# Attention in one layer on eight cores: the sums over V turned in 32 by 32 blocks by VectorE instead of whole by TensorE

## The chip, the cores and the metric

The kernel runs on all 8 cores of one Trainium2 chip, four on each of two dies. The cores do not speak to each other: two batches of 1024 rows are shared by four cores each, and a core computes 256 query rows of its batch against all 1024 keys. The time is device microseconds of the slowest core, as the median of the runs shown. A profile is one execution; its page is that of its slowest core, core 2.

## The reference, cut to what matters

```python
xn = _layernorm(x, axis=-1)                      # x: (2, 1024, 128) fp32
Q, K, V = (heads(W) for W in (WQ, WK, WV))       # of xn; 16 heads of 8
score = einsum('bhqd,bhkd->bhqk', Q, K) / sqrt(8) + mask    # causal
score = exp(score - max(score, axis=-1))
score = score / sum(score, axis=-1)
out = einsum('bhqk,bhkd->bhqd', score, V) ... reshape(B, S, 128)
x + out @ WO + fp8_gemm(xn, kernel) + bias       # the dense part in fp8, scaled
```

The kernel divides by the sum of exponentials after the product with V: V has a column of ones beside its 8 columns of a head, so a product gives the unnormalised sums and the divisor together.

## The kernel before

A core's work has two stages. In the first, up to about 22 us, the rows are normalised, turned and projected to Q and K, and each fp32 value of these is cut into three bf16 parts. The parts are then spread by DMA (`spread_queries`, `spread_keys`) to rows of `qt` and `kr`, so that one bf16 product adds six terms. SP issues most of these transfers, ScalarE some; each queue runs in order.

The second stage goes over four groups of four heads (`NG`, `J`). For a group there are ten products A (`max_scores`), scores only used for the row maxima: TensorE writes a PSUM bank of a ring of three, and VectorE's `take_max` frees it. When all ten are done, five small VectorE steps make the negative maxima in three bf16 parts. `turn_max` (T) turns them and, in the same bank, adds the queries by an identity product, and the result is copied to `qz`, by ScalarE for groups 0 to 2 and by VectorE for group 3. From `qz` come the real scores, in five steps a group (S): TensorE, then ScalarE's exponential (`exponentiate`), then the product with V (`values`, V), which adds up in one bank, `ps_out`. Scores of a step wait for the exponential two steps before, V for its own exponential. After a group's fifth V, ScalarE copies the sums to `raw` (`take_out`), which frees `ps_out` for the next group.

`raw` holds a head's 8 sums and its divisor on 9 of 32 partitions, with queries along the row. `turn_out` (O) turns it by TensorE in blocks of 128 by 128, VectorE inverts the divisors and writes the quotients to `att`. Behind the last group the chain goes on: `att` is turned again, ScalarE copies it, two products with WO follow, and VectorE adds x, dense part and bias to y.

TensorE's order is written out as a string, `ORDER`, one letter for each piece; the other engines take their pieces in the order in which it names them. D is the dense product, v and p are projections, x turns rows.

Of the kernel before, what the change touches and what calls it, by code (L numbers as in the profile page):

```python
# [18 lines left out]
fp32 = mybir.dt.float32  # L19
# [9 lines left out]
H = 16  # L29
# [106 lines left out]
def plan():  # L136

    names = {"T": "turn", "S": "scores", "V": "values", "O": "turn out", "D": "dense", "x": "turn x", "p": "project", "v": "project v"}
# [9 lines left out]
UNITS = [op for op in PLAN if op[0] in ("A", "turn", "turn out", "dense")]  # L148
# [5 lines left out]
def layer_kernel(nc, xk, xq, w_in, wf, s_in, s_k, bias, consts_in, bits_in, out):  # L154
    ctx = ExitStack()
    with ctx:
# [18 lines left out]
        w_sb = sb("w_sb", [128, 4, D], fp32)  # L175
# [14 lines left out]
        raw = sb("raw", [128, NG, SQ], fp32)  # L190
        sums_inverse = sb("sums_inverse", [128, NG, QT, J], fp32)
        att = sb("att", [128, QT, H, DK], fp32)
# [27 lines left out]
        ps_y, ps_attT = ps[:, 0:QT, 0:D], ps[:, QT:2 * QT, 0:128]  # L220
# [42 lines left out]
        out_free = sem("out_free")  # L263
        out_turned = sem("out_turned")
        sums_ready = sem("sums_ready")
        att_ready = sem("att_ready")
        att_turned = sem("att_turned")
# [147 lines left out]
        def _(act):  # L415
            load_x(act, 1, xk[0])
            for n in range(2):
                act.dma_start(w_sb[:, 2 * n:2 * n + 2, :], w_in[:, 2 * n:2 * n + 2, :]).then_inc(w_loaded[n], 16)
# [63 lines left out]
            def take_out(g):  # L482

                act.wait_ge(probs_free, NSTEP * (g + 1))
                if g < NG - 1:
                    act.activation(raw[:, g, :], ps_out, ACT.Copy).then_inc(out_free, 1)
                else:
                    for t in range(QT):
                        act.activation(raw[:, g, t * 128:(t + 1) * 128], ps_out[:, t * 128:(t + 1) * 128], ACT.Copy).then_inc(out_free, 1)
# [11 lines left out]
            for op in PLAN:  # L501
                if op[0] == "scores":
                    exponentiate(op[1])
                elif op[0] == "turn" and op[1] in TURN_ON_ACT:
                    u = UNIT_AT[op]
                    act.wait_ge(bank_ready, u + 1)
                    write_queries(op[1], lambda to, bank: act.activation(to, bank, ACT.Copy), ps_a[:, u % A_RING, :]  # L507
                                  ).then_inc(max_rows, 1)
                elif op[0] == "values" and op[1] % NSTEP == NSTEP - 1:
                    take_out(op[1] // NSTEP)  # L510
            for t in range(QT):
                act.wait_ge(att_turned, t + 1)
                act.activation(attT[:, t * 128:(t + 1) * 128], ps_attT[:, t, :], ACT.Copy).then_inc(attT_ready, 1)

        @block.vector
        def _(dve):
# [88 lines left out]

            steps_left = []
            for u, unit in enumerate(UNITS):
                g = unit[1]
# [5 lines left out]
                if unit[0] == "turn" and g in TURN_ON_ACT:  # L614
                    continue
                if unit == ("turn out", NG - 1):
                    continue
# [13 lines left out]
                elif unit[0] == "turn":  # L631
                    write_queries(g, dve.tensor_copy, bank).then_inc(max_rows, 1)
                elif unit[0] == "dense":
# [3 lines left out]
                else:  # L637

                    heads = bank[:, 0:SQ].rearrange("p (t j e) -> p t j e", t=QT, j=J)
                    dve.reciprocal(sums_inverse[:, g, :, :], heads[:, :, :, DK]).then_inc(sums_ready, 1)  # L640
                    dve.wait_ge(sums_ready, g + 1)
                    for t in range(QT):
                        last = dve.tensor_tensor(att[:, t, J * g:J * (g + 1), :], heads[:, t, :, 0:DK],
                                                 sums_inverse[:, g, t, :].unsqueeze(2).broadcast_to([128, J, DK]), ALU.mult)
                    last.then_inc(bank_free, 1)
                    if g == NG - 2:
                        dve.wait_ge(bias_added, 1)
                        dve.tensor_tensor(x_dense[:], xs[:, 0:QT, :], dense_bias[:], ALU.add).then_inc(x_added, 1)
            for t in range(QT):
                dve.wait_ge(out_turned, t + 1)  # L650
                heads = ps_a[:, (len(UNITS) - 1 + t) % A_RING, 0:128].rearrange("p (j e) -> p j e", j=J)
                dve.reciprocal(sums_inverse[:, NG - 1, t, :], heads[:, :, DK]).then_inc(sums_ready, 1)
                dve.wait_ge(sums_ready, NG + t)
                dve.tensor_tensor(att[:, t, J * (NG - 1):, :], heads[:, :, 0:DK],
                                  sums_inverse[:, NG - 1, t, :].unsqueeze(2).broadcast_to([128, J, DK]), ALU.mult).then_inc(att_ready, 1)
            dve.wait_ge(x_added, 1)
            for t in range(QT):
                dve.wait_ge(y_ready, t + 1)
                dve.tensor_tensor(y[:, t, :], ps_y[:, t, :], x_dense[:, t, :], ALU.add).then_inc(y_done, 1)

        @block.tensor
        def _(pe):
# [101 lines left out]
            def turn_max(g):  # L764
# [4 lines left out]
                for h in range(2):  # L769
# [5 lines left out]
                for s in range(NS):  # L775
                    for h in range(2):
# [3 lines left out]
                                         start=False, stop=(s == NS - 1), skip_group_check=True)  # L780
                last.then_inc(bank_ready, 1)

            def turn_out(g):

                u = UNIT_AT["turn out", g]
                wait_bank(u)
                if g == NG - 1:
                    wait_used(u + 1 - A_RING)
                    for t in range(QT):
                        pe.wait_ge(out_free, g + 1 + t)  # L790
                        pe.transpose(ps_a[:, (u + t) % A_RING, 0:128], raw[:, g, t * 128:(t + 1) * 128], const("eye")).then_inc(out_turned, 1)
                    return
                pe.wait_ge(out_free, g + 1)
                for t in range(QT):
                    last = pe.transpose(ps_a[:, u % A_RING, t * 128:(t + 1) * 128], raw[:, g, t * 128:(t + 1) * 128], const("eye"))  # L795
                last.then_inc(bank_ready, 1)
# [56 lines left out]
            for op in PLAN:  # L853
# [12 lines left out]
                elif op[0] == "turn out":  # L866
                    turn_out(op[1])
                elif op[0] == "scores":
                    scores(op[1])
                else:  # L870
# [4 lines left out]
            pe.wait_ge(probs_ready, NSTEP * NG)  # L875
            for t in range(QT):
                pe.wait_ge(att_ready, t + 1)
                pe.transpose(ps_attT[:, t, :], att[:, t, :, :].rearrange("p h d -> p (h d)"), const("eye")).then_inc(att_turned, 1)
            for t in range(QT):
                pe.wait_ge(attT_ready, t + 1)  # L880
                pe.matmul(ps_y[:, t, :], attT[:, t * 128:(t + 1) * 128], w_sb[:, 3, :], start=True, stop=True).then_inc(y_ready, 1)  # L881
# [66 lines left out]
```

## Time and profile before

| what | value |
|---|---|
| time of three runs | 60.79, 60.92 and 61.29 us, median 60.92 |
| the profiled execution's time | 61.01 us |
| its span | 59.5 us (cores from 58.6 to 59.5) |
| TensorE (PE) busy | 51.1 us, 86% |
| VectorE (DVE) busy | 38.4 us, 65% |
| ScalarE (ACT) busy | 32.6 us, 55% |
| GpSimd (POOL) busy | 28.6 us, 48% |
| exponentials | 20, 18.2 us |
| maxima over a bank (`take_max`) | 40, 24.1 us |
| granted TensorE clock, core 2 | 0.985 over the span, 1.00 in each window from 0 to 55 us |

The span goes from the first to the last instruction of a core; the time also counts what lies around it, 1.51 us in this execution. PEld is the load of weights, which overlaps with products. A name such as `SPq` is the queue or sequencer of an engine.

### The profile page before, as it was taken

Reading aid. Unit: us, or ns where it says so; the run is one execution under the profiler, and the core shown is the slowest. Engines: PE = TensorE matmul, PEld = TensorE weight load, DVE = VectorE, ACT = ScalarE, POOL = GpSimd, SP = SyncE. Lnnn points to the kernel's source line nnn. Section 1 sums busy time; section 2 is a strip of 40 time slices with the busy share of each in tenths; the row PEclk is TensorE's granted clock in tenths of the full one; section 3 lists DMA queues with packets and bytes.
Section 4 is the critical chain, followed back from the end, with each engine's and each line's share of the span. In section 5 each row is a group of like instructions: output and inputs, shape, how many; then the busy total and the mean of one; then the engine's idle time right before and its main releaser. Section 6 shows DMA issues by size and latency. Waiting matters only on the chain.

```text
span 59.5 us, 2454 instructions; the slowest of 8 cores (58.6 to 59.5 us)
## 1 busy us (share of the span) xinstructions
PE 51.1 (86%) x896; PEld 26.1 (44%) x896; DVE 38.4 (65%) x119; ACT 32.6 (55%) x50; POOL 28.6 (48%) x43
## 2 busy tenths in 40 slices
PE   0999888599998998989999899999979999993720
PEld 0333155232133766736455463465436555551410
DVE  1609595858929668799999499993955712612230
ACT  0090228646170943559944589486969469962300
POOL 4999130465707487778786888887000040000000
PEclk9999999999999999999999999999999999999985
DMA  0298632047572997000000000000000000000003
GB/s 0 52 288 101 213 63 52 4 98 185 140 203 61 248 256 154 0 11 0 0 11 0 6 0 11 0 0 11 0 0 11 0 0 6 11 0 0 0 0 88
DMA packets 4459, 3.40 MB, mean 57 GB/s; under 512 B 992, under 2 KB 4192, under 8 KB 4448
## 3 DMA queue, kind: packets, MB, share of 16 engines
q1 hardware_dynamic: 3008, 1.97, 13.5%
q10 hardware_dynamic: 1440, 1.28, 9.8%
q8 instruction: 7, 0.11, 0.9%
q14 instruction: 4, 0.03, 0.3%
HBM read 1.15 MB, written 0.13 MB: 22 GB/s over the span
## 4 chain that ended last, share of the span: by engine, by line
PE 53%; SPq 13%; DMA 11%; DVE 6%; issue 6%; ACT 5%; DVEq 0%; ACTq 0%
PE ps L838 17%; PE ps L817 11%; PE ps L751 10%; SPq L305 6%; SPq L299 6%; DMA kr<-parts 6%; DMA xs<-xq 5%; PE ps L759 2%; DVE stats L528 2%; DVE xn L290 2%; PE ps L697 2%; PE ps L771 2%; PE ps L795 2%; PE ps L826 2%; PE ps L881 1%
## 5 line engine op out<-in xcount | busy, mean ns | idle before, releaser
L584 DVE TENSOR_REDUCE half_max<-ps 128x1 f32<-128x512 f32 (+1 forms) x32 | 19.7, 651 | 4.8 <-PE ps L759 3.2
L496 ACT ACTIVATE probs<-ps 128x1024 f32<-128x1024 f32 (+1 forms) x20 | 18.2, 938 | 5.9 <-PE ps L826 5.8
L838 PE MATMUL ps<-probs,vr 128*32 128x256 f32 (+7 forms) x256 | 11.4, 293 | 0.1
L751 PE MATMUL ps<-kr,qt 64*32 64x512 bf16 (+3 forms) x144 | 8.0, 330 | 0.4 <-DMA kr<-parts 0.4
L751 PE MATMUL ps<-qk,q_first 64*32 64x512 f32 (+3 forms) x96 | 7.5, 490 | 0.9 <-DVE qk L563 0.7
L817 PE MATMUL ps<-qz,kr 64*128 64x256 bf16 (+7 forms) x128 | 7.4, 225 | 0.5 <-ACT qz L507 0.5
L666 PE MATMUL ps<-idle 128*128 128x512 bf16 x14 | 5.6, 581 | 1.6 <-DVE idle L517 1.6
L759 PE MATMUL ps<-bits 64*32 64x128 bf16 (+1 forms) x96 | 5.8, 234 | 0.3 <-issue 0.3
L838 PEld LDWEIGHTS ps<-probs,vr 128*32 128x32 f32 x256 | 4.8, 109 | 2.8 <-issue 1.4
L389 POOL TENSOR_TENSOR rest<-qk,parts 128x512 f32<-128x512 f32 (+1 forms) x3 | 3.0, 999 | 5.4 <-ACT parts L451 5.4
L817 PEld LDWEIGHTS ps<-qz,kr 64*128 64x128 bf16 x128 | 3.2, 94 | 5.2 <-issue 5.0
L580 DVE TENSOR_REDUCE half_max<-ps 128x2 f32<-128x256 f32 (+1 forms) x8 | 4.4, 555 | 1.2 <-PE ps L759 1.0
L751 PEld LDWEIGHTS ps<-kr,qt 64*32 64x32 bf16 x144 | 2.9, 89 | 3.9 <-issue 2.2
L826 PE MATMUL ps<-bits 64*128 64x128 bf16 (+1 forms) x40 | 4.2, 205 | 0.0
L751 PEld LDWEIGHTS ps<-qk,q_first 64*32 64x32 f32 x96 | 2.2, 105 | 4.2 <-issue 4.0
L666 PEld LDWEIGHTS ps<-idle 128*128 128x128 bf16 x14 | 1.9, 138 | 4.8 <-issue 4.8
L393 POOL TENSOR_TENSOR parts<-rest,parts 128x512 bf16<-128x512 f32 (+1 forms) x3 | 3.0, 994 | 1.9 <-ACT parts L451 1.9
L348 POOL MEMSET kr<- 128x4096 f32 x1 | 3.5, 3511 | 0.4 <-POOLq L885 0.4
L411 POOL TENSOR_TENSOR dense_bias<-dense,bias_sb 128x256 bf16<-128x256 bf16 x1 | 0.7, 667 | 5.9 <-DVE dense L635 5.9
L433 ACT ACTIVATE xnT<-ps 128x512 f32<-128x512 f32 (+1 forms) x3 | 1.6, 526 | 3.5 <-PE ps L676 3.5
L528 DVE BATCH_NORM_STATS2 stats<-xs 128x6 f32<-128x128 f32 x10 | 2.1, 276 | 1.8 <-DMA xs<-xq 1.8
L759 PEld LDWEIGHTS ps<-bits 64*32 64x32 bf16 x96 | 2.6, 92 | 1.3 <-issue 1.2
(89 smaller groups left out, 72.0 us busy)
## 6 DMA issues: line engine op xcount, KB each, us to landing
kr<-parts SPq DMA_DIRECT2D x8, 128.0 KB, 3.3
kr<-parts ACTq DMA_DIRECT2D x4, 128.0 KB, 3.3
xs<-xk ACTq DMA_DIRECT2D x1, 256.0 KB, 3.4
w_sb<-w_in ACTq DMA_DIRECT2D x2, 128.0 KB, 6.0
xs<-xk SPq DMA_DIRECT2D x1, 256.0 KB, 6.1
qt<-parts SPq DMA_DIRECT2D x4, 64.0 KB, 2.0
xs<-xq SPq DMA_DIRECT2D x1, 128.0 KB, 3.2
qt<-parts ACTq DMA_DIRECT2D x2, 64.0 KB, 3.1
```

Source lines behind the costliest of these rows:

```text
L299: eng.dma_start(qt[i:128:8, :, :].rearrange("p a t -> p (a t)"), parts[:, p, 0:SQ]).then_inc(q_loaded, 16)
L305: eng.dma_start(kr[i:128:8, n, :, :].rearrange("p a t -> p (a t)"), parts[:, p, CUTS[n + 1]]).then_inc(k_loaded[n], 16)
L348: pool.memset(kr[:].rearrange("p n a t -> p (n a t)").bitcast(fp32), BF16_ONES).then_inc(rows_set, 1)
L496: act.activation(probs[:, n % P_RING, :].rearrange("p (n c) -> p n c", n=J)[:, :, 0:used], ps_scores[:, n % S_RING, :, :].rearrange("p b ( ...
L580: return dve.tensor_reduce(flat[:, ends[0]:ends[1] + 1:ends[1] - ends[0]], bank[:, 0:2 * 128 * pieces[0][3]].rearrange("p (u k) -> p u k", ...
L584: last = dve.tensor_reduce(flat[:, at:at + 1], bank[:, col:col + 128 * tiles], AX.X, ALU.max, negate=True)
L666: pe.matmul(ps[:, 7, :], idle[:, 0:128], idle[:], start=True, stop=True)
L751: last = pe.matmul(bank[STRIP * n:STRIP * (n + 1), col:col + tiles * 128], queries, keys, start=(m == 0), stop=not masked and m == len(pie ...
L759: last = pe.matmul(diagonals if apart > 128 else diagonals.rearrange("p (u c) -> p u c", u=count), strip_eye[rows, 0:STRIP], mask[rows, :] ...
L817: pe.matmul(banks[:, h, at:at + width(t)], tile_keys(2 * g + a, t)[rows], qz[rows, 2 * g + a, STRIP * t:SQ], start=(at == 0), stop=False, ...
L826: last = pe.matmul(diagonals, mask[rows, :], strip_eye[rows, 0:2 * pieces * STRIP].rearrange("p (a u c) -> p a u c", a=2, u=pieces), start ...
L838: last = pe.matmul(ps_out[32 * j:32 * j + 32, STRIP * t:SQ], vr[:, t, VC * (J * g + j):VC * (J * g + j) + VW], probs[:, n % P_RING, at:at ...
```

## The change

`raw` is no longer turned by TensorE. VectorE's transposition takes blocks of 32 by 32 where they stand: one instruction turns a group's sums into `by_query` (`turn_out`), so that each block has queries on partitions, and heads' sums and divisor along the row. A reciprocal (`invert_sums`) and a product (`divide`) follow, and the quotients of all four groups are put side by side in `divided`. A second transposition (`turn_back`) then gives `attT` for the products with WO, whose rows are put in another order on the host (`wo_in`). In the last group VectorE reads `ps_out` itself, in two halves. The letter O is now the product with WO alone, F is a third of a group's steps on VectorE. The units O leave the ring of three banks.

In group 3 the queries are not added by TensorE but by VectorE as it takes the turned maxima out of PSUM. `ORDER` is another string. WO is loaded apart and last on SP's queue. The second part's keys of the first half are issued by ScalarE instead of SP, and some of the second half's the other way.

```diff
 ORDER = (
-    "AAxAApAAAAAAvAAAvTAASAASAASAASVAAVVAASVTVAASAASAASVAAVSAAVST"
-    "VVAASASAASVSVTSDVSVOVSSVOOSVSVVVO"
+    "AAxAApAAAAAAvAAAvTAASAASAASAAVSAAVVAAVTASAASVAASAASVAASVASTV"
+    "FAASASAAVVFSSVTSDVSVSVVFSFFSVFFFVSVFVVO"
 )
...
             spread_keys(sp, 0, 0)
-            spread_keys(sp, 1, 0)
             spread_queries(sp, 2)
             spread_keys(sp, 2, 0)
-            spread_keys(sp, 0, 1, [2])
+            spread_keys(sp, 0, 1, [1, 2])
+            spread_keys(sp, 1, 1, [4])
             spread_keys(sp, 2, 1)
+            sp.dma_start(wo_sb[:], wo_in).then_inc(wo_loaded, 16)
...
             cut_part(1, 1)
+            spread_keys(act, 1, 0)
             take_qk(2)
             cut_part(0, 2)
-            spread_keys(act, 0, 1, [0, 1])
+            spread_keys(act, 0, 1, [0])
             cut_part(1, 2)
             act.activation(warm[:], eps[:], ACT.Exp).then_inc(table_loaded, 1)
-            spread_keys(act, 1, 1)
+            spread_keys(act, 1, 1, [3])
...
-            for t in range(QT):
-                act.wait_ge(att_turned, t + 1)
-                act.activation(attT[:, t * 128:(t + 1) * 128], ps_attT[:, t, :], ACT.Copy).then_inc(attT_ready, 1)
...
+            def turn_out(g, tile=None):
+                at = part_of(tile)
+                if tile is None:
+                    dve.wait_ge(out_free, g + 1)
+                    source = raw[:, g, :]
+                else:
+                    dve.wait_ge(probs_free, NSTEP * NG)
+                    source = ps_out[:, 32 * at.start:32 * at.stop]
+                dve.transpose(by_query[:, g, at, :].rearrange("p s c -> p (s c)"), source).then_inc(out_turned, 1)
+
+            def invert_sums(g, tile=None):
+                at = part_of(tile)
+                dve.wait_ge(out_turned, g + 1 + (tile or 0))
+                dve.reciprocal(sums_inverse[:, g, at], by_query[:, g, at, DK]).then_inc(sums_ready, 1)
+
+            def divide(g, tile=None):
+                at = part_of(tile)
+                dve.wait_ge(sums_ready, g + 1 + (tile or 0))
+                dve.tensor_tensor(divided[:, at, g, :], by_query[:, g, at, 0:DK],
+                                  sums_inverse[:, g, at].unsqueeze(2).broadcast_to([128, at.stop - at.start, DK]), ALU.mult
+                                  ).then_inc(att_ready, 1)
+
+            def turn_back(tile):
+                at = part_of(tile)
+                dve.wait_ge(att_ready, NG + tile)
+                dve.transpose(attT[:, 32 * at.start:32 * at.stop], divided[:, at, :, :].rearrange("p s g d -> p (s g d)")
+                              ).then_inc(attT_ready, 1)
...
+            def add_queries(g, to, max_rows_of):
+                queries = qt[:, 2 * g:2 * g + 2, :].rearrange("p a (s r) -> p a s r", s=NS)
+                dve.wait_ge(q_loaded, 16 * TERMS)
+                return dve.tensor_tensor(to, max_rows_of, queries, ALU.add)
...
-                    write_queries(g, dve.tensor_copy, bank).then_inc(max_rows, 1)
+                    write_queries(g, partial(add_queries, g), bank).then_inc(max_rows, 1)
...
+            for take_part in (turn_out, invert_sums, divide):
+                for t in range(QT):
+                    take_part(NG - 1, t)
             for t in range(QT):
...
+                turn_back(t)
...
-                for h in range(2):
+                for h in range(2) if g in TURN_ON_ACT else ():
...
+            def output():
+
+                wait_bank(len(UNITS))
+                wait_bank(len(UNITS) + 1)
+                pe.wait_ge(wo_loaded, 16)
                 for t in range(QT):
+                    pe.wait_ge(attT_ready, t + 1)
+                    pe.matmul(ps_y[t], attT[:, t * 128:(t + 1) * 128], wo_sb[:], start=True, stop=True).then_inc(y_ready, 1)
```

TensorE from group 3's last maxima product (`ps<-kr,qt`, with its masks from `bits`) to the first scores of group 3 (`ps<-qz,kr 128x256`). A product `ps<-probs,vr` is a step of V. Before:

```order
L751 MATMUL ps<-kr,qt 32x256 x8
L759 MATMUL ps<-bits 32x2x128 x4
...
L838 MATMUL ps<-probs,vr 32x256 x4
...
L838 MATMUL ps<-probs,vr 32x32 x4
L838 MATMUL ps<-probs,vr 32x224 x4
L771 MATMUL ps<-qt,bits 64x512 x2
L779 MATMUL ps<-bits,max_parts 64x64 x16
...
L838 MATMUL ps<-probs,vr 32x64 x4
L838 MATMUL ps<-probs,vr 32x192 x4
L817 MATMUL ps<-qz,kr 128x256 x4
```

And now:

```order
L780 MATMUL ps<-kr,qt 32x256 x8
L788 MATMUL ps<-bits 32x2x128 x4
L861 MATMUL ps<-probs,vr 32x96 x4
L861 MATMUL ps<-probs,vr 32x160 x4
L861 MATMUL ps<-probs,vr 32x128 x4
...
L861 MATMUL ps<-probs,vr 32x256 x4
L808 MATMUL ps<-bits,max_parts 64x64 x16
...
L861 MATMUL ps<-probs,vr 32x32 x4
L861 MATMUL ps<-probs,vr 32x224 x4
L840 MATMUL ps<-qz,kr 128x256 x4
```

Group 1's last two steps of V (96 and 160 columns, then 128) have moved behind the maxima product, group 2's second step (32 and 224) behind the turn, and the identity product `ps<-qt,bits` is gone.

TensorE at the end, from the last scores. Before:

```order
L826 MATMUL ps<-bits 128x2x32 x2
L838 MATMUL ps<-probs,vr 32x64 x4
L838 MATMUL ps<-probs,vr 32x192 x4
L838 MATMUL ps<-probs,vr 32x96 x4
L838 MATMUL ps<-probs,vr 32x160 x4
L838 MATMUL ps<-probs,vr 32x128 x4
L791 MATMUL ps<-consts,raw 128x128 x2
L878 MATMUL ps<-consts,att 128x128 x2
L881 MATMUL ps<-w_sb,attT 128x128 x2
```

And now:

```order
L849 MATMUL ps<-bits 128x2x32 x2
L861 MATMUL ps<-probs,vr 32x64 x4
L861 MATMUL ps<-probs,vr 32x192 x4
L861 MATMUL ps<-probs,vr 32x96 x4
L861 MATMUL ps<-probs,vr 32x160 x4
L861 MATMUL ps<-probs,vr 32x128 x4
L819 MATMUL ps<-wo_sb,attT 128x128 x2
```

The two turns between the last V and the products with WO are gone.

VectorE from the copy of group 3's turned maxima (`qz<-ps`) to the end. Before:

```order
L314 CAST qz<-ps 128x512
L635 TENSOR_SCALAR dense<-ps,scale_both 128x256
L640 RECIPROCAL sums_inverse<-ps 128x8
L643 TENSOR_TENSOR att<-ps,sums_inverse 128x32 x2
...
L648 TENSOR_TENSOR x_dense<-xs,dense_bias 128x256
L652 RECIPROCAL sums_inverse<-ps 128x4
L654 TENSOR_TENSOR att<-ps,sums_inverse 128x32
...
L659 TENSOR_TENSOR y<-ps,x_dense 128x128 x2
```

And now:

```order
L641 TENSOR_TENSOR qz<-ps,qt 128x512
L675 TENSOR_SCALAR dense<-ps,scale_both 128x256
...
L679 TENSOR_TENSOR x_dense<-xs,dense_bias 128x256
L618 STREAM_TRANSPOSE by_query<-ps 128x128 x2
L623 RECIPROCAL sums_inverse<-by_query 128x4 x2
...
L635 STREAM_TRANSPOSE attT<-divided 128x128 x2
L688 TENSOR_TENSOR y<-ps,x_dense 128x128 x2
```

Between `dense` and `x_dense` stand the turns, reciprocals and quotients of groups 1 and 2; group 0's turn stands among group 3's maxima. The last group's steps come in pairs, one for each half of the queries.

## Rows read from the trace of the kernel before

**Rows 1.** List of cores: span, mean granted TensorE clock.
```profile
core 1: 59.2 us, clock 0.989
core 2: 59.5 us, clock 0.985
```

**Rows 2.** Timeline of PE, cores 2 and 1: start, us, operation [idle before <-releaser].
```profile
22.55 0.74 PE L751 MATMUL ps<-kr,qt 64*32 64x512 bf16 x12 [0.37 <-DMA kr<-parts]
...
22.82 0.61 PE L751 MATMUL ps<-kr,qt 64*32 64x512 bf16 x12
```

**Rows 3.** Windows of core 2: busy us of PE, PEld, DVE, ACT, POOL; clock; DMA.
```profile
35.00:40.00 5.00, 5.00 (x132) 2.51 (x124) 4.86 (x13) 3.91 (x5) 4.23 (x6) 1.00 0.02 3
...
45.00:50.00 5.00, 4.90 (x117) 2.88 (x118) 2.15 (x8) 3.67 (x6) 0.67 (x1) 1.00 0.02 3
```

**Rows 4.** Chain of waits, core 2, 43 to 53.7 us: start, us, what.
```profile
43.11 0.31 issue
...
45.04 0.58 PE ps L838 x16
45.62 0.34 PE ps L771 x2
...
47.28 0.40 PE ps L817 x4
...
48.28 0.37 PE ps L795 x2
...
50.41 0.59 PE ps L795 x4
...
52.20 1.45 PE ps L838 x40
```

**Rows 5.** The same chain from 53.7 us to its end.
```profile
54.56 0.20 DVE sums_inverse L652
...
54.85 0.20 DVE att L654
55.05 0.14 issue
...
56.01 0.86 PE ps L881 x4
...
56.96 0.29 DVE y L659
```

**Rows 6.** Groups by line and form (count, busy us, mean ns); second row from the timeline.
```profile
L643 DVE TENSOR_TENSOR att<-ps,sums_inverse 128x32 f32<-128x32 f32 x6 | 1.0, 188 | 0.5 <-issue 0.2
...
51.70 0.29 DVE L643 TENSOR_TENSOR att<-ps,sums_inverse 128x32 f32<-128x32 f32 x2
...
L659 DVE TENSOR_TENSOR y<-ps,x_dense 128x128 f32<-128x128 f32 x2 | 0.6, 292 | 1.2 <-PE ps L881 1.1
...
L290 POOL TENSOR_SCALAR xn<-xs,moments,rstd 128x128 f32<-128x128 f32 x1 | 0.8, 838 | 1.2 <-DVE rstd L540 1.2
...
L314 DVE CAST qz<-ps 128x512 bf16<-128x512 f32 x1 | 0.7, 693 | 0.7 <-PE ps L779 0.7
```

**Rows 7.** Timeline of DVE, core 2, 41 to 46 us.
```profile
41.30 1.62 DVE L584 TENSOR_REDUCE half_max<-ps 128x1 f32<-128x384 f32 x3 [0.97 <-PE ps L759]
...
45.44 0.20 DVE L603 TENSOR_TENSOR max_parts<-max_rest,max_parts 128x8 bf16<-128x8 f32 x1
```

**Rows 8.** Timeline of ACT, core 2, 49 to 53.1 us.
```profile
49.13 0.38 ACT L486 ACTIVATE raw<-ps 128x256 f32<-128x256 f32 x1 [0.25 <-PE ps L838]
49.56 3.48 ACT L496 ACTIVATE probs<-ps 128x1024 f32<-128x1024 f32 x4
```

**Rows 9.** Timelines of SP's and ScalarE's queues and of ACT, core 2, 12 to 17 us.
```profile
12.63 1.24 ACTq L299 DMA_DIRECT2D qt<-parts  x2
...
16.62 0.60 ACT L441 ACTIVATE qk<-ps 128x512 f32<-128x512 f32 x1 [1.55 <-PE ps L690]
...
16.90 1.78 SPq L299 DMA_DIRECT2D qt<-parts  x1
```

More of the change, by code:

```diff
@@ L136, in plan @@
 def plan():
-    names = {"T": "turn", "S": "scores", "V": "values", "O": "turn out", "D": "dense", "x": "turn x", "p": "project", "v": "project v"}
+    names = {"T": "turn", "S": "scores", "V": "values", "O": "output", "F": "finish", "D": "dense", "x": "turn x", "p": "project", "v": "project v"}
     count, ops = {}, []
@@ L147, with layer_kernel @@
 PLAN = plan()
-UNITS = [op for op in PLAN if op[0] in ("A", "turn", "turn out", "dense")]
+UNITS = [op for op in PLAN if op[0] in ("A", "turn", "dense")]
 UNIT_AT = {unit: u for u, unit in enumerate(UNITS)}
 FREED = [sum(unit[0] != "turn" for unit in UNITS[:u + 1]) for u in range(len(UNITS))]
-def layer_kernel(nc, xk, xq, w_in, wf, s_in, s_k, bias, consts_in, bits_in, out):
+def layer_kernel(nc, xk, xq, w_in, wo_in, wf, s_in, s_k, bias, consts_in, bits_in, out):
     ctx = ExitStack()
@@ L219, in layer_kernel @@
         Q_BANK, K_BANKS, K_HALF_BANK, V_BANKS = 3, [0, 1], 6, [7, 3]
-        ps_y, ps_attT = ps[:, 0:QT, 0:D], ps[:, QT:2 * QT, 0:128]
+        ps_y = [ps_a[:, (len(UNITS) + t) % A_RING, 0:D] for t in range(QT)]
         x_loaded = [sem(f"x_loaded{n}") for n in range(len(CHUNKS))]
@@ L416, in _ @@
             load_x(act, 1, xk[0])
-            for n in range(2):
-                act.dma_start(w_sb[:, 2 * n:2 * n + 2, :], w_in[:, 2 * n:2 * n + 2, :]).then_inc(w_loaded[n], 16)
+            act.dma_start(w_sb[:, 0:2, :], w_in[:, 0:2, :]).then_inc(w_loaded[0], 16)
+            act.dma_start(w_sb[:, 2:3, :], w_in[:, 2:3, :]).then_inc(w_loaded[1], 16)
             act.dma_start(bits[:], bits_in).then_inc(bits_loaded, 16)
@@ L508, in _ @@
                                   ).then_inc(max_rows, 1)
-                elif op[0] == "values" and op[1] % NSTEP == NSTEP - 1:
+                elif op[0] == "values" and op[1] % NSTEP == NSTEP - 1 and op[1] < NG * NSTEP - 1:
                     take_out(op[1] // NSTEP)
-            for t in range(QT):
-                act.wait_ge(att_turned, t + 1)
-                act.activation(attT[:, t * 128:(t + 1) * 128], ps_attT[:, t, :], ACT.Copy).then_inc(attT_ready, 1)
         @block.vector
@@ L609, in _ @@
+            steps_left = []
+            for unit in PLAN:
+                if unit[0] == "finish":
+                    g, third = divmod(unit[1], 3)
+                    (turn_out, invert_sums, divide)[third](g)
+                if unit not in UNIT_AT:
+                    continue
+                u, g = UNIT_AT[unit], unit[1]
                 bank = ps_a[:, u % A_RING, :]
@@ L631, in _ @@
                 elif unit[0] == "turn":
-                    write_queries(g, dve.tensor_copy, bank).then_inc(max_rows, 1)
-                elif unit[0] == "dense":
+                    write_queries(g, partial(add_queries, g), bank).then_inc(max_rows, 1)
+                else:
                     dve.tensor_scalar(dense[:], bank[:, 0:QT * D].rearrange("p (t d) -> p t d", t=QT), scale_both[:, 0:1], None,
                                       ALU.mult).then_inc(bank_free, 1)
[L637 to L648, printed above, removed]
-            for t in range(QT):
[L650 to L655, printed above, removed]
+            dve.wait_ge(bias_added, 1)
+            dve.tensor_tensor(x_dense[:], xs[:, 0:QT, :], dense_bias[:], ALU.add).then_inc(x_added, 1)
+            for take_part in (turn_out, invert_sums, divide):
+                for t in range(QT):
+                    take_part(NG - 1, t)
+            for t in range(QT):
+                turn_back(t)
             dve.wait_ge(x_added, 1)
@@ L779, in turn_max @@
                         last = pe.matmul(ps_a[half, u % A_RING, HALF * s:HALF * (s + 1)], max_parts[:, g, s, :], ident[:, source],
-                                         start=False, stop=(s == NS - 1), skip_group_check=True)
+                                         start=(g not in TURN_ON_ACT and s == 0), stop=(s == NS - 1), skip_group_check=True)
                 last.then_inc(bank_ready, 1)
[L783 to L793, printed above, removed]
+            def output():
+                wait_bank(len(UNITS))
+                wait_bank(len(UNITS) + 1)
+                pe.wait_ge(wo_loaded, 16)
                 for t in range(QT):
-                    last = pe.transpose(ps_a[:, u % A_RING, t * 128:(t + 1) * 128], raw[:, g, t * 128:(t + 1) * 128], const("eye"))
-                last.then_inc(bank_ready, 1)
+                    pe.wait_ge(attT_ready, t + 1)
+                    pe.matmul(ps_y[t], attT[:, t * 128:(t + 1) * 128], wo_sb[:], start=True, stop=True).then_inc(y_ready, 1)
             def scores(n):
@@ L865, in _ @@
                     dense_product()
-                elif op[0] == "turn out":
-                    turn_out(op[1])
+                elif op[0] == "output":
+                    output()
                 elif op[0] == "scores":
                     scores(op[1])
-                else:
+                elif op[0] == "values":
                     values(op[1])
[L875 to L881, printed above, removed]
 def build_program(inputs):
```

29 lines of the change are left out of this document (14 added, 15 removed).

## The prediction, made before the changed kernel ran

> **What bounds the kernel now.** The list of cores comes first, since the time is that of the slowest: core 2 has 59.5 us, and core 1 with 59.2 is close behind [rows 1]. Then TensorE's timeline where the first bf16 products with spread keys begin: core 2 waits 0.37 us there for a transfer, core 1 begins without a wait [rows 2]. From there the chain of waits stays on TensorE on both until the last product with V. So a transfer that lands earlier helps core 2 and not core 1. The windows say who is near a limit: from 35 to 40 us PE is busy all 5.00 us and VectorE 4.86; from 45 to 50 PE still has 4.90, VectorE only 2.15 [rows 3]. What is taken from TensorE after 45 us shortens the chain, and VectorE has room there for more. In the chain itself the last V ends at 52.20 + 1.45 = 53.65 [rows 4]. Behind it stand eight short steps in turn, on ACT, PE, DVE twice, PE, ACT, PE and DVE, until y ends at 56.96 + 0.29 = 57.25 [rows 5]: 3.60 us in which engines hardly overlap.
>
> **Taken from TensorE ahead of the last V.** Three pieces of the chain go: the two identity products ahead of group 3's maxima (0.34), the first turn-out (0.37) and the next two together (0.59) [rows 4], 1.30 us. All lie between 45.6 and 51.0, inside TensorE's unbroken chain. The queries are added by VectorE as it takes the turned maxima out of PSUM. That copy took 0.69 for 128x512 [rows 6]; an addition of this shape has a second operand from SBUF and I take the same. Meanwhile TensorE has scores 14, the dense product and one values step, as before, so a price of 0.69 stays covered; each 0.1 above it would show.
>
> Is what the chain then needs ready earlier too? Group 3's last maxima were complete at 45.44 + 0.20 = 45.64 [rows 7]. The new order puts two values steps that stood ahead of the last maxima product behind it (0.58 for a full one [rows 4], and by half its columns an estimated 0.29 for a group's last): the maxima can come 0.87 earlier. It puts one values step less ahead of the fourth turn, which can start 0.58 earlier, at 45.04. VectorE gets the first 32 by 32 turn (128x256, estimated 0.35) and a reciprocal (0.20) in between; it had a gap of 0.97 there [rows 7], which takes the turn, and the reciprocal stands ahead of the last step of the maxima. So they are ready at 45.64 - 0.87 + 0.20 = 44.97, just in time. ScalarE is late next. From score 15 on it has five exponentials (3.48 for four, so 4.35) and a copy of 0.38 [rows 8]; with 0.5 before the first and 0.45 from the last to the end of the last values step this is 5.7. TensorE's own work there is 53.65 - 47.28 = 6.37 [rows 4], less 0.96 of turn-outs, plus the values step of 0.58 that comes behind: 6.0. With under 0.3 us to spare on both sides I count 1.1 of the 1.30 and give 0.2 back to small waits.
>
> **The end.** ScalarE's copies go, the last turn-out, and TensorE's turns of the divided sums. In their place VectorE turns, inverts, divides and turns back, each in two halves. No row shows a 32 by 32 turn. The nearest is VectorE's addition of 128x128 out of PSUM, 0.292 [rows 6]; the bounds are a reciprocal's 0.20 [rows 5] below and GpSimd's 0.838 for 128x128 above [rows 6]. I take 0.29, as as many elements pass the same engine. Two independent products of 128x32 took 0.29 together at 0.188 each [rows 6]: the second begins 0.10 after the first, so neighbours overlap by 0.09. A result costs 0.09 to the next step on VectorE, and as much from PE; to PE it costs 0.14 [rows 5]. From VectorE's first start: turns 0 to 0.29 and 0.20 to 0.49; reciprocals 0.40 to 0.60 and 0.58 to 0.78; divisions 0.69 to 0.88 and 0.87 to 1.06; turns back 0.97 to 1.26 and 1.17 to 1.46; the products with WO, 0.86 for two [rows 5], 1.40 to 1.83 and to 2.26; y 1.92 to 2.21 and 2.35 to 2.64. With 0.09 ahead of it that is 2.73 in place of 3.60: 0.87 gained.
>
> The Trainium skill (VectorE: DVE Perf Modes, section The three transpose paths) has 311 ns for 128x128 in bf16 on VectorE; by that the sum would be about 0.06 longer.
>
> The rows of the two products show neighbours that overlap. Against it speaks a rule of the same page (section The DRAIN you can't avoid): the next operation does not start until the pipeline has emptied, unless it is one that is not held back. The trace does not agree with its strict form, 0.10 from start to start against a length of 0.188; if the turns keep to it all the same, the eight stand end to end, which is a rival below.
>
> **The transfers.** On SP's queue the second part's keys no longer stand ahead of the third part's queries, so these and the keys behind them start over a microsecond earlier, and core 2's wait of 0.37 goes. ScalarE issues the two spreads instead, in its pause before qk's last copy: it waited 1.55 us for PE there until 16.62, and two such issues took it 1.24 [rows 9], so 0.3 is left. WO comes by a transfer of its own, needed some 30 us later: nothing.
>
> **The sum.** Core 1: 59.2 - 1.1 - 0.87 = 57.2. Core 2: 59.5 - 0.37 - 1.1 - 0.87 = 57.2. The profiled execution took 61.01, 1.51 over its span: 58.7. It lay 0.09 above the median of 60.92, so I forecast **58.6 us**. Its own range goes from all 1.30 kept with turns of 0.25 (58.2) to another 0.4 lost (59.0). Chance 0.45.
>
> **Rivals.**
> - VectorE paces the middle. It is busy 4.86 of 5 from 35 to 40 us, TensorE gets a bank back only when its maximum is taken, and the first new turn stands in VectorE's queue ahead of group 3's later maxima. If this gives back the whole 1.1, only the end gains: 59.7. Against it: the gap of 0.97 just behind that stretch. 0.14.
> - VectorE's operations at the end do not overlap. From the rows: turns to 0.58, reciprocals to 0.98, divisions to 1.36, turns back to 1.65 and 1.94, WO to 2.65, y to 3.03; 3.12 in place of 2.73: 59.0. 0.12.
> - ScalarE's two issues are slow. One on SP's queue took 1.78 [rows 9]; two at 1.05 to 1.45 would end 0.6 to 1.4 after 16.62 and hold up qk's last copy, without which TensorE has nothing to do: 59.2 to 60.0. Against it: few transfers stand in that queue. 0.07.
> - The turn is slow, the case that ends slower. Four stand in series at the end, so each 0.1 us over 0.29 costs 0.4. At GpSimd's 0.838 that gives 60.8, no change; from 1.02 each it is above 61.5. A turn of 128x256 would then be 2 us, twice the gap that should take it. 0.12, half of it no change and half slower.
> - The new order also removes waits. One of 0.31 stands between two masks of the last maxima product [rows 4]. With all 1.30 kept and 0.3 to 0.5 more: 58.1 to 57.9. 0.10.
>
> That the change does not do what it says is no case: the order of TensorE's work shows the turn-outs gone.
>
> **Chances and range.** About 1% is what a measurement of this kernel can tell from no change, so below 60.3 is faster and above 61.5 slower. Faster: 0.45, 0.12, 0.10, nearly all of the first rival (0.13) and of the third (0.06), 0.86. Same: 0.06 of the slow turns and 0.02 of those two, 0.08. Slower: 0.06. The range, 57.9 to 60.0, leaves out the slow turns (0.12) and some 0.06 at the edges of the others.
>
> **What would show it.** A last V that ends at 51.9 to 52.6 on the slowest core, and some 2.7 us from there to the end of y; a turn of 128x128 at 0.29; the addition to the queries at 0.69 and no wait of TensorE for it; no wait for keys at 22 us on any core; ScalarE's last qk copy still waiting for PE. Wrong would be: TensorE waiting on VectorE's maxima between 36 and 45 us, turns above 0.4, an end of 3 us or more.

## The result, and the profile after

The changed kernel takes 59.45 us (median of 4 runs, 58.61 to 60.42) against 61.11 for the kernel before in the same comparison (4 runs, 60.79 to 61.31). The ratio is 0.962, with a 95% interval of 0.955 to 0.969: faster by 3 to 4.5%. Two of the four runs, the profiled one (59.95 us) among them, had one or two cores 1 to 3 us behind the rest, at a lower granted clock; the ratio leaves these two out, and rows below are of undisturbed cores of the profiled execution.

The list of cores after the change (span, mean granted clock), which answers to [rows 1]; core 5 is the late one:

```profile
core 1: 56.2 us, clock 1.000
core 2: 56.8 us, clock 1.000
...
core 5: 58.4 us, clock 0.962
```

On the timeline of PE, core 2 begins its first product with spread keys without the wait of 0.37 that [rows 2] show:

```profile
22.44 0.61 PE L780 MATMUL ps<-kr,qt 64*32 64x512 bf16 x12
```

The windows of core 2 (busy us of PE, PEld, DVE, ACT, POOL, then clock and DMA), against [rows 3]:

```profile
35.00:40.00 5.00, 5.00 (x130) 2.50 (x118) 4.78 (x13) 4.54 (x7) 4.09 (x7) 1.00 0.01 3
45.00:50.00 5.00, 4.83 (x126) 2.88 (x124) 2.77 (x9) 4.49 (x7) 0.67 (x1) 1.00 0.02 5
```

From 45 to 50 us ScalarE went from 3.67 to 4.49 of 5 us. TensorE is still full there, now with steps of V in place of turn-outs, and ScalarE is almost so.

The chain of waits of core 1, from the last step of V ahead of group 3's turn to the last V, against [rows 4] (L861 V, L808 turned maxima, L840 scores, L872 dense):

```profile
43.28 0.64 PE ps L861 x8
43.92 0.37 PE ps L808 x16
44.30 0.23 PE ps L840 x4
...
44.57 0.27 PE ps L872 x2
44.84 0.58 PE ps L861 x16
...
45.43 0.40 PE ps L840 x4
...
49.87 1.45 PE ps L861 x40
```

No identity product and no turn-out is left, and the chain stays on PE to 51.32. On core 2 it passes through two exponentials of ScalarE on the way:

```profile
46.73 0.89 ACT probs L499
...
47.71 1.03 ACT probs L499
```

The end behind the last V, against [rows 5], from the timelines of DVE and PE of core 2, where the chain has the last V end at 51.96:

```profile
52.05 0.51 DVE L618 STREAM_TRANSPOSE by_query<-ps 128x128 f32<-128x128 f32 x2 [1.51 <-PE ps L861]
52.49 0.36 DVE L623 RECIPROCAL sums_inverse<-by_query 128x4 f32<-128x4 f32 x2
52.77 0.38 DVE L628 TENSOR_TENSOR divided<-by_query,sums_inverse 128x32 f32<-128x32 f32 x2
53.06 0.51 DVE L635 STREAM_TRANSPOSE attT<-divided 128x128 f32<-128x128 f32 x2
...
53.52 0.68 PE L819 MATMUL ps<-wo_sb,attT 128*128 128x128 f32 x4 [1.60 <-DVE attT L635]
...
54.09 0.52 DVE L688 TENSOR_TENSOR y<-ps,x_dense 128x128 f32<-128x128 f32 x2 [0.52 <-PE ps L819]
```

Each row starts before the one above it has ended. From 51.96 to the end of y, 54.60 by the chain, it is 2.64 us, where it was 3.60.

To compare cores that begin at different moments, three lengths are read from each core's timelines from here on. **Front**: from the start of the first product with spread keys to the start of the product of group 3's turned maxima. **Back**: from there to the end of the last V. **End**: from there to the end of y (by the timelines, which put the last V's end 0.03 earlier than the chain). The expectations quoted further down count front + back to a point 0.07 earlier: 29.3 to 29.5 in them is 29.40 to 29.57 here. Medians over eight cores, in us:

| kernel | front | back | front + back | end |
|---|---|---|---|---|
| before | 22.91 | 7.82 | 30.73 | 3.64 to 3.98 |
| changed | 22.13 | 7.43 | 29.52 | 2.68 to 2.69 |
| before, new order alone | 22.33 | 8.19 | 30.51 | 3.64 to 3.95 |
| changed, order of before | 22.88 | 7.26 | 30.14 | 2.68 to 2.69 |
| changed, with identity product | 22.30 | 7.25 | 29.55 | 2.68 to 2.69 |
| changed, key transfers of before | 22.11 | 7.38 | 29.54 | 2.68 to 2.69 |
| changed, 1.1 us more on VectorE | 22.28 | 7.71 | 29.99 | 2.68 to 2.69 |
| changed, early steps of VectorE later | 22.06 | 7.43 | 29.49 | 2.68 |
| the last one, group 2's queries by VectorE too | 21.95 | 7.41 | 29.32 | 2.68 to 2.69 |

(Medians of parts need not add up to that of the whole.) In most rows the eight cores lie within 0.3 us of each other in front + back; in the kernel before, cores 0, 1 and 4 have 30.42 to 30.48 and the other five 30.73 to 31.07. On cores 2, 3 and 7 one of the masks of group 3's last maxima product waits, 0.31 on core 2 by [rows 4]; on cores 5 and 6 that product itself starts 0.2 to 0.3 late in the stage.

One line of the diff ahead of the prediction is misprinted: the first string of the new `ORDER` is `AAxAApAAAAAAvAAAvTAAASASAASAAVSAAVVAAVTASAASVAASAASVAASVASTV`. No step of the prediction rests on the difference.

### The profile page after: what moved, and what is told of

It is laid out like the page before. It is cut to its first block, busy times and chain, and to the rows that moved or that the text cites. A ratio compares the mean times of both kernels' runs of the same rounds, so it can differ in the third digit from the quotient of the medians.

```text
span 58.4 us, 2427 instructions; the slowest of 8 cores (56.0 to 58.4 us)
## 1 busy us (share of the span) xinstructions
PE 49.9 (85%) x884; PEld 25.6 (44%) x884; DVE 39.7 (68%) x123; ACT 31.2 (53%) x46; POOL 28.7 (49%) x43
## 3 DMA queue, kind: packets, MB, share of 16 engines
q10 hardware_dynamic: 1440, 1.21, 7.6%
## 4 chain that ended last, share of the span: by engine, by line
PE 71%; DVE 9%; DMA 7%; issue 5%; ACT 2%; DVEq 0%; ACTq 0%
PE ps L780 21%; PE ps L861 17%; PE ps L840 10%; DMA xs<-xq 7%; PE ps L726 4%; PE ps L719 4%; PE ps L788 3%; PE ps L705 3%; DVE stats L527 2%; PE ps L808 2%; DVE xn L295 2%; PE ps L800 2%; ACT probs L499 2%; PE ps L715 2%; PE ps L849 2%
## 5 line engine op out<-in xcount | busy, mean ns | idle before, releaser
L861 PE MATMUL ps<-probs,vr 128*32 128x256 f32 (+7 forms) x256 | 11.1, 292 | 0.1
L840 PE MATMUL ps<-qz,kr 64*128 64x256 bf16 (+7 forms) x128 | 7.5, 224 | 0.2
L861 PEld LDWEIGHTS ps<-probs,vr 128*32 128x32 f32 x256 | 5.1, 109 | 2.9 <-issue 1.5
L840 PEld LDWEIGHTS ps<-qz,kr 64*128 64x128 bf16 x128 | 3.3, 94 | 4.8 <-issue 4.7
L705 PE MATMUL ps<-consts,xn 128*128 128x128 f32 x10 | 2.2, 304 | 1.4 <-DVE xn L295 1.3
```

The costliest lines, as they stand in the source:

```text
L705: last = pe.transpose(ps[:, TURN_BANKS[n], i * 128:(i + 1) * 128], xn[:, first + i, :], const("eye"))
L840: pe.matmul(banks[:, h, at:at + width(t)], tile_keys(2 * g + a, t)[rows], qz[rows, 2 * g + a, STRIP * t:SQ], start=(at == 0), stop=False, ...
L861: last = pe.matmul(ps_out[32 * j:32 * j + 32, STRIP * t:SQ], vr[:, t, VC * (J * g + j):VC * (J * g + j) + VW], probs[:, n % P_RING, at:at ...
```

## The experiments

**The queries back on TensorE.** Group 3's identity product returns; VectorE copies instead of adding.

```diff
-                    write_queries(g, partial(add_queries, g), bank).then_inc(max_rows, 1)
+                    write_queries(g, dve.tensor_copy, bank).then_inc(max_rows, 1)
...
-                for h in range(2) if g in TURN_ON_ACT else ():
+                for h in range(2):
...
-                                          start=(g not in TURN_ON_ACT and s == 0), stop=(s == NS - 1), skip_group_check=True)
+                                          start=False, stop=(s == NS - 1), skip_group_check=True)
```

> The changed kernel, but group 3's queries are added by TensorE's identity products again and VectorE only copies. Stage measured on each core: from the first bf16 product with spread keys to the end of the last V, 29.3 to 29.5 us in the changed kernel. Theory A (TensorE's chain bounds this stage, so its work shows in full): stage +0.34, 29.7 to 29.85, time about 0.3 longer. Theory B (the fourth turn waits for VectorE's maxima, ready at 44.40 against a start of 44.58, so the products hide): stage +0 to +0.15.

Measured: 58.76 us, ratio to the kernel before 0.961 (0.954 to 0.968), not to be told from the change. Front + back is 29.55 against 29.52. So by the median over the cores the identity product's 0.34 is worth 0.03. The chain of core 1 shows where it goes (L800 identity):

```profile
43.55 0.64 PE ps L861 x8
44.19 0.34 PE ps L800 x2
44.53 0.25 PE ps L808 x16
44.78 0.22 PE ps L840 x4
...
45.03 0.22 PE ps L872 x2
...
45.84 0.39 PE ps L840 x4
...
46.42 0.89 ACT probs L499
...
47.40 1.03 ACT probs L499
...
50.28 1.36 PE ps L861 x40
```

Behind the identity product the maxima take 0.25; alone, in the changed kernel, 0.37. PE's loads of weights for them, on the timelines of core 1 of the changed kernel and of this one:

```profile
43.85 0.33 PEld L808 LDWEIGHTS ps<-bits,max_parts 128*64 128x64 bf16 x16 [0.41 <-issue]
```

```profile
44.15 0.52 PEld L808 LDWEIGHTS ps<-bits,max_parts 128*64 128x64 bf16 x16
```

With the identity ahead (it runs from 44.12) the loads begin 0.21 before the product's own start at 44.36 on the timeline; without it they begin with the product, at 43.85. So 0.12 of the 0.34 can be read as a cover for these loads. From the start of the turn to the second scores behind it (44.19 to 45.84 here, 43.92 to 45.43 in the change) only 1.65 - 1.51 = 0.14 is left, and from there to the end of the last V this kernel is 0.09 shorter: 5.80 (45.84 to 51.64) against 5.89 (45.43 to 51.32). The 0.09 lies in the last V: by the chains its 40 products take 1.36 here and 1.45 on core 1 of the change. By the timelines they take 1.40 on all eight cores here; in the change 1.40 on cores 0, 2 and 4, which are 0.14 to 0.15 ahead of this kernel in front + back, and 1.49 on the other five. So the identity product is worth 0.15 at most. What makes the last V longer on five cores was not looked into.

Theory B had the size and not the reason. The product of turned maxima starts 0.42 behind the maxima's last step here and 0.18 in the change, so the identity product did not stand in a wait for them.

**The keys' transfers as before**, with WO's transfer still apart.

```diff
             spread_keys(sp, 0, 0)
+            spread_keys(sp, 1, 0)
             spread_queries(sp, 2)
             spread_keys(sp, 2, 0)
-            spread_keys(sp, 0, 1, [1, 2])
-            spread_keys(sp, 1, 1, [4])
+            spread_keys(sp, 0, 1, [2])
...
-            spread_keys(act, 1, 0)
             take_qk(2)
             cut_part(0, 2)
-            spread_keys(act, 0, 1, [0])
+            spread_keys(act, 0, 1, [0, 1])
...
-            spread_keys(act, 1, 1, [3])
+            spread_keys(act, 1, 1)
```

> The changed kernel with the queues of the key transfers as before (SP issues the second part's keys). Theory A: on the cores whose keys land late, about three of eight, the wait of 0.3 to 0.4 us ahead of the first bf16 product with spread keys comes back, none on the others; the stage from there to the last V stays at 29.3 to 29.5; time +0 to +0.3, since another core may be the slowest. Theory B (ScalarE's two issues cost as much as they free): time the same or 0.2 shorter.

Measured: 58.97 us, ratio 0.964 (0.953 to 0.975). No core waits for keys here, and on all eight the first product with them starts 10.44 to 10.48 us after group 0's first maxima product. In the change seven cores have 10.45 to 10.48 and core 2 has 10.66. So the moved transfers gain nothing that shows: the wait of 0.37 goes without them too. Whether WO's own transfer removed it or it comes and goes between executions stays open; in the kernel before cores 2, 4 and 5 had it in one execution (0.37, 0.40 and 0.29), and with the new order alone, whose transfers are those of before, core 6 had it (0.37).

**The order of before**, with the turn-outs still on VectorE.

```diff
-    "AAxAApAAAAAAvAAAvTAAASASAASAAVSAAVVAAVTASAASVAASAASVAASVASTV"
-    "FAASASAAVVFSSVTSDVSVSVVFSFFSVFFFVSVFVVO"
+    "AAxAApAAAAAAvAAAvTAASAASAASAASVAAVVAASVTVAASAASAASVAAVSAAVST"
+    "VVAASASAASVSVTSDVSVFFFVSSVFFFFFFSVSVVVO"
```

> The changed kernel with TensorE's order as before; the turn-outs are VectorE's, three steps of a group where the turn-out stood, at the end WO. Theory A (the new order pays, because maxima come earlier and give ScalarE's last exponentials a start): stage from the first bf16 product with spread keys to the last V 29.8 to 30.2. Theory B (the gain of that stage is only the 1.30 us of products taken off TensorE): 30.4 - 1.3 = 29.1 to 29.5, no longer than the changed kernel.

Measured: 59.44 us, ratio 0.971 (0.963 to 0.978); front + back is 30.14, 0.6 longer than in the change. Six cores have 30.13 to 30.20, with a late mask or a late last maxima product of group 3 as in the kernel before; cores 2 and 6, which have neither, have 29.92 and 29.90. The chain of core 1:

```profile
42.81 0.70 DVE half_max L579
...
44.43 0.21 DVE max_parts L602
44.64 0.14 issue
44.78 0.44 PE ps L808 x16
...
46.92 0.72 ACT probs L499
...
47.84 0.18 ACT raw L492
...
48.12 1.03 ACT probs L499
...
50.57 1.50 PE ps L861 x40
```

With the steps of V gone to the front again, TensorE comes to the turn before VectorE has the maxima, and waits until 0.14 behind their last step, which ends at 44.64. In the kernel before the product of turned maxima started 0.15 to 0.16 behind that step on all eight cores, so without its identity product it could hardly have started earlier. Behind the turn it waits for ScalarE's exponentials. What is taken from TensorE alone leaves two other engines on the chain.

**The new order alone**, on the kernel before, with the turn-outs where TensorE has them.

```diff
-    "AAxAApAAAAAAvAAAvTAASAASAASAASVAAVVAASVTVAASAASAASVAAVSAAVST"
-    "VVAASASAASVSVTSDVSVOVSSVOOSVSVVVO"
+    "AAxAApAAAAAAvAAAvTAAASASAASAAVSAAVVAAVTASAASVAASAASVAASVASTV"
+    "AASASAAVVSSVTSDVSVSOVVSSVOOVSVVVO"
```

> The kernel before with the new order alone: turn-outs and all else stay with TensorE, as O between the same neighbours as near as the new order allows. Stage from the first bf16 product with spread keys to the last V, 30.4 on the undisturbed cores of the kernel before. Theory A (the order brings group 3's maxima ahead, whoever turns the sums): 29.8 to 30.2. Theory B (with the 1.30 us of products still on TensorE it stays the bound, and an order only pays once they are off): 30.3 to 30.7. The end behind the last V as before, 3.7 to 4.0.

Measured: 60.94 us, ratio 0.997 (0.994 to 1.001): no change. Its chain on core 0 (L771 identity, L779 turned maxima, L795 turn-outs) stays on PE:

```profile
43.92 0.34 PE ps L771 x2
44.26 0.25 PE ps L779 x16
...
46.98 0.37 PE ps L795 x2
...
49.54 0.59 PE ps L795 x4
...
50.95 1.36 PE ps L838 x40
```

The front is shorter by 0.3 against the three even cores of before (22.33 against 22.59 to 22.65), the back longer by 8.19 - 7.82 = 0.37: the steps of V have only changed their place. With the run above, the four kernels make a square. In the old order it takes the cores on which neither group 3's last maxima product nor its masks are late, since in the new order they are late on none:

| front + back | turn-outs on TensorE | turn-outs on VectorE |
|---|---|---|
| old order, cores not late | 30.42 to 30.48, median 30.48 (cores 0, 1, 4) | 29.90 and 29.92 (cores 2, 6) |
| new order, all cores | 30.48 to 30.57, median 30.51 | 29.40 to 29.57, median 29.52 |

The right column has the queries' addition on VectorE and the moved transfers as well, worth 0.03 and nothing that shows by the first two experiments. The order alone gives nothing, the turn-outs alone 0.57, and both together 0.96. By medians of all eight cores it is 0.22, 0.59 and 1.21. Either way the two give 0.4 more together than added up. The backs say why, with the chains above. With the old order the turn-outs' 0.96 shortens the back from 7.82 to 7.26, where ScalarE is on the chain: 0.56 counts and 0.4 is lost. With the identity still there the new order's back goes from 8.19 to 7.25, the same length, and 0.94 of 0.96 counts, since the order had put 0.37 of V behind the turn to fill that time.

**VectorE loaded more.** Three turns of 128x256 more (their result is not used), behind group 0's turn-out.

```diff
+        spare = sb("spare", [128, 3, SQ], fp32)
...
+                    if unit[1] == 0:
+                        for n in range(3):
+                            dve.transpose(spare[:, n, :], raw[:, 0, :])
```

> The changed kernel with three more turns of 128x256 on VectorE, into a spare tile, right behind group 0's turn and ahead of group 3's last maxima: 3 x about 0.36 = 1.1 us more. Theory A (VectorE has a gap of 0.70 there and its maxima are ready 0.18 before TensorE's turn): stage from the first bf16 product with spread keys to the last V +0.2 to +0.4. Theory B (VectorE paces this stage): +1.1. Theory C (VectorE far from the bound): +0 to +0.1.

Measured: 60.12 us, ratio 0.971 (0.960 to 0.983); front + back 29.99, so 0.47 of some 1.1 us of added work (1.06 on core 1) reaches the last V. About 0.6 was free.

**VectorE loaded less in the middle.** Group 0's steps on VectorE stand behind group 3's turn.

```diff
-    "FAASASAAVVFSSVTSDVSVSVVFSFFSVFFFVSVFVVO"
+    "AASASAAVVSSVTSDVSFFVSVVFSFFSVFFFVSVFVVO"
```

> The changed kernel with group 0's turn and reciprocal moved behind group 3's turned maxima: 0.65 us less of VectorE's work ahead of these. Stage 29.3 to 29.5 in the changed kernel. Theory A (VectorE paces part of it; three more turns cost 0.45 there): stage 29.15 to 29.3. Theory B (TensorE is ready for its turn only 0.2 to 0.3 after the maxima): no change, 29.3 to 29.5.

Measured: 58.86 us, ratio 0.961 (0.954 to 0.968), front + back 29.49 against 29.52: nothing to gain there. In this order VectorE does not pace the middle.

**Group 2's queries added by VectorE too**, on the kernel just shown: `TURN_ON_ACT = (0, 1)` in place of `(0, 1, 2)`.

> As the kernel with the turn moved later, and VectorE also adds the queries to group 2's turned maxima in place of TensorE's two identity products and ScalarE's copy. Theory A (identity products cost TensorE only some 0.05, as in group 3; VectorE has the 0.65 taken from it to pay for the 0.69): 29.3 to 29.5. Theory B (TensorE's 0.34 counts in group 2, where it does not wait for maxima): 29.0 to 29.2. Theory C (VectorE is late for the next maxima): 29.6 to 29.9.

Measured: 59.33 us, ratio 0.959 (0.952 to 0.967). Six cores have a front + back of 29.24 to 29.40, cores 1 and 5 29.67 and 29.69. The six are some 0.15 ahead of the kernel just shown, between theories A and B, and the two are as late as theory C. The slowest core decides the time, and no gain over the change can be told. No version tried here beats the change by more than its measurement is uncertain.

**The clock of the products with WO.** In the kernel before the pair of products with WO took 0.85 on five cores at a granted clock of 1.00, and 1.16 to 1.20 on cores 3, 6 and 7, where the clock fell to 0.50 before or during the pair; in the change 0.68 at 1.00 on all eight. From 0.85 to 0.68 is not the clock: on core 2 of the kernel before the second product started 0.39 behind the first (56.01 and 56.40), 0.14 after ScalarE's second copy had ended (56.26); in the change it started 0.30 behind. Two kernels ask about the clock. The first puts three turns that nobody uses ahead of the turns back, so that the pair comes about 1 us later:

```diff
+        spare = sb("spare", [128, 3, SQ], fp32)
...
+            for n in range(3):
+                dve.transpose(spare[:, n, :], raw[:, 0, :])
             for t in range(QT):
                 turn_back(t)
```

> The changed kernel with three turns of 128x256 by VectorE (values that nobody uses) ahead of the turns back, so that the products with WO start about 1.0 us later, after a longer idle time of TensorE. Theory (these products run at the clock that TensorE is granted by then, and the clock falls when it has stood idle): on some cores the pair takes 0.68 us at a granted clock of 1.00, on others about 1.2 at 0.50, as on cores 3, 6 and 7 of the kernel before. Rival (the pair was longer before because of what stood ahead of it on TensorE, fp32 turns): 0.68 on all eight cores. End behind the last V 3.7 where the pair takes 0.68, 4.2 where it takes 1.2.

The second has these turns as well, and TensorE works on zeros in that wait:

```diff
                 pe.wait_ge(wo_loaded, 16)
+                for _ in range(10):
+                    pe.matmul(ps[:, 0, :], idle[:, 0:128], idle[:], start=True, stop=True)
                 for t in range(QT):
```

> The same with ten bf16 products of 128x512 on zeros into a bank that nobody reads any more, ahead of the wait for the turns back, so that TensorE works in most of that wait (some 2.2 us of it). Theory of the clock: the granted clock stays at 1.00 on all eight cores until the products with WO, the pair takes 0.68 on all, and the end behind the last V is 3.7 on all. Rival: as long as in the kernel without the ten products, core by core.

Measured: without filling, six cores have 0.68, core 5 has 0.77 and core 0 has 1.19; with it all eight have 0.68. Another execution of the unfilled kernel, ahead of these, had 1.19 to 1.20 on cores 1, 3, 4 and 6 and 0.68 on the other four. In both the pair started 2.56 us behind the last V. Where it started 1.60 behind, as in the change and the six experiments built on it, all 56 cores had 0.68. The window of core 0 in which the pair runs, without and with filling (the columns as above; PE's busy time, and the clock as the third number from the end):

```profile
54.00:55.00 1.00, 0.84 (x4) 0.87 (x4) 0.21 (x2) 0.00 (x0) 0.00 (x0) 0.50 0.00 0
```

```profile
54.00:55.00 1.00, 0.72 (x5) 0.52 (x4) 0.48 (x4) 0.00 (x0) 0.00 (x0) 1.00 0.00 0
```

The same products on the same core take 1.19 at the lower of the two levels, 1.2 GHz, after a wait in which TensorE did nothing, and 0.68 at 2.4 GHz after one in which it worked. What stands ahead of them in form, bf16 or fp32, does not decide it: in the unfilled kernel the same instructions stand ahead on the cores that keep the clock. So the wait makes a fall possible and does not fix it: the same wait with TensorE at rest left the clock up on 10 of 16 cores. These were single executions, the filled kernel's too; which core falls differs from one to the next, and why was not tried.

## Why the prediction came out so

**What bounds the kernel.** That TensorE's chain ends the stage held on core 1, whose chain after the change stays on PE to 51.32. On core 2 it passes through ScalarE, which the prediction named as late next.

**The three pieces of 1.30, of which 1.1 was to count.** The turn-outs' 0.96 counted, 0.94 of it in the backs above. The step that failed is the other term, the two identity products: 0.34 of path in the working, 0.03 by the median on the chip and 0.15 on the best three cores. The working took a row's length in the chain for its worth. But the product behind it got longer by 0.12 when it stood alone, some 0.1 more went ahead of the second scores, and on five cores the last V took 0.09 longer. The prediction gave back 0.2 for small waits without saying whose gain they would eat, so that its 1.1 came nearly right. On cores 0, 1 and 4, on which group 3's last maxima product was not late before, 30.42 to 30.48 became 29.40 to 29.57: 0.91 to 1.08, not 1.1.

**The maxima in time.** The forecast had them ready at 44.97 in place of 45.64 on core 2. They were ready at 44.40, and TensorE came to them 0.2 later, at 44.58 on the timeline. Part of this is that the core began its stage 0.11 earlier, and more that waits around the maxima's last product went, as below. On cores 0, 1 and 4, which had none, the maxima came 0.55 to 0.62 earlier in the stage, where 0.67 was forecast. The addition of the queries took 0.692 for the 0.69 taken, and TensorE did not wait for it beyond its other work.

**The end.** 2.73 was forecast and 2.64 measured. A turn of 128x128 takes 0.296 out of PSUM and 0.290 out of SBUF, by the groups of DVE by form on core 2:

```profile
L618 DVE STREAM_TRANSPOSE by_query<-ps 128x128 f32<-128x128 f32 x2 | 0.5, 296 | 1.5 <-PE ps L861 1.5
...
L635 DVE STREAM_TRANSPOSE attT<-divided 128x128 f32<-128x128 f32 x2 | 0.5, 290 | 0.0
```

This was the price taken, and the rival of a slow turn is out. The Trainium skill (VectorE: DVE Perf Modes, section The three transpose paths) has 311 ns for this size in bf16; the rows are in fp32 and lie 5 to 7% below it by their means. The second of a pair begins 0.24 behind the first (52.05 and 52.29), where the working had 0.20. The rival in which the steps stand end to end (3.12) is out too. The same page of the Trainium skill (section The DRAIN you can't avoid) states that an operation starts only when the pipeline has emptied, and that one which is not held starts earlier. The first turn of a pair took 0.32 and the second began after 0.24, so these rows are not of the strict form. The working erred by 0.18 in the other direction in one term: it took 0.86 for the pair with WO from [rows 5], in which the second product waited for ScalarE, and it was 0.68. With slightly longer steps ahead of it this leaves the 0.09.

**The transfers.** The wait of 0.37 went, as forecast. That the move of the keys did it is not shown, since it is gone with the old queues too. The rival of slow issues by ScalarE came true in small on one core. On core 2 the two issues took 1.62, and qk's last copy began at 17.01 where TensorE's projection had ended at 16.65, by the timelines of ScalarE's queue and of ACT, against [rows 9]:

```profile
15.29 1.62 ACTq L310 DMA_DIRECT2D kr<-parts  x2
17.01 0.60 ACT L447 ACTIVATE qk<-ps 128x512 f32<-128x512 f32 x1 [1.80 <-PE ps L719]
```

On the other seven they took 1.18 to 1.29 and the copy still waited for PE. So of the 0.3 that was to be left 0.2 to 0.3 was there on seven cores, and core 2 began its stage 0.2 later than it could.

**VectorE's pace.** The rival that it gives back the whole 1.1 is out by both runs that changed its load: 1.1 more costs 0.47, less gains nothing. In the old order it is VectorE's maxima that the turn waits for, as the run with that order shows.

**The new order removes waits.** This rival, held at 0.10, came true in part beside the forecast: waits went, but the 1.30 was not kept. The five cores of the kernel before that were 0.3 to 0.6 longer than the other three (one of them core 2, with 31.07) have nothing of it under the new order, and the order alone on the kernel before puts all eight at 30.48 to 30.57. Core 2 so went from 31.07 to 29.48. Why the old order makes some cores wait, and not others, was not tried.

**The sum.** Spans of 57.2 were forecast. In the runs of 58.61 and 58.95 us the slowest cores had 57.1 and 57.4, against the forecast of 58.6. This agreement is in part luck: one term of 0.34 was nearly all wrong, and waits that some cores lost made up for it.

## What to carry to other kernels

A piece in the chain of waits is worth its length only until the next engine's own chain begins: ask how long the stretch behind a hand-over would be on that other engine alone, and move work from ahead of the hand-over to behind it to fill what comes free. So an order that gains nothing by itself can be what makes a removal pay in full (0.57 of 0.96 without it here), and the two should be tried as a square of four kernels. Where a product's weights seem to be loaded under a short product ahead of it, that one can cost less than it shows; and a series of short steps on one engine is summed from start to start, not by lengths.

## What was not expected of the hardware

The clock that TensorE is granted for its last two products can fall while it waits for them: from 2.4 to 1.2 GHz, with 1.16 to 1.20 us for the pair in place of 0.85 in the kernel before, and cores of one execution on either side. With the shorter end it fell on no core of the change, which is 0.3 us on the cores that fell. Nothing in the prediction had it, though the granted clock stood in the windows of those cores. When ten products on zeros kept TensorE at work through the longer wait, the lower level was not seen on any core, in one execution.
